# Down products batch by batch, and the last group's queries between its down products

## The diff under test

The down products of a group go batch by batch, both experts of one batch after another, instead of expert by expert. The last group comes out of the loops of SyncE, TensorE, ScalarE and VectorE. In it the statistics are computed for one batch at a time, each once its two results are in X, and a batch's queries are computed with the results of the next batch between the steps of `turn`. TensorE has the first two batches' `turn_input`, `product` and the stack of the batch before them between the down products 4 to 7, and ScalarE takes one square root for each batch. The core of the diff:

```diff
@@ -934,11 +934,13 @@
             store_group(1)
             sp.wait_ge(fw_cast, 4)
             sp.dma_start(ff_dram, fb[:]).then_inc(x_out, 16)
-            with sp.Fori(2, GROUPS) as gi:
+            with sp.Fori(2, GROUPS - 1) as gi:
                 for j in range(GROUP):
                     store_stack((gi - 1) * GROUP + j - 1, 1 - j % 2)
                 store_group(gi)
-            for b in range(B - GROUP - 1, B):
+            for b in range(B - 2 * GROUP - 1, B):
+                if b == B - GROUP + 1:
+                    store_group(GROUPS - 1)
                 store_stack(b, b % 2)
             sp.wait_ge(x_out, 16 * (GROUPS + 1))
             for u in range(2):
@@ -957,7 +959,7 @@
                 last.then_inc(up_full, 1)
 
             def down_product(gi, m, first):
-                k, j = m // GROUP, m % GROUP
+                k, j = m % TOP_E, m // TOP_E
                 if first and m == 0:
                     pe.wait_ge(down_in, 32 * TOP_E)
                 pe.wait_ge(h_ready, gi * UPS + (k + 1) * FC + UR)
@@ -991,7 +993,7 @@
                                             stackq[u][:, r * H // 2 + h, :, :].rearrange("s d t -> s (d t)"), t["identb"][0:S, 0:S])
                     last.then_inc(st_full, 1)
 
-            def group(gi, queries, first=GROUP):
+            def group(gi, queries, first=GROUP, last=False):
 
                 for n in range(UPS + YS):
                     if n < UPS:
@@ -1006,12 +1008,20 @@
                             product(b, j % 2)
                         if j >= first and n == STACK_AT[j]:
                             turn_stack(b - 1, 1 - j % 2)
+                    for j in range(GROUP // 2):
+                        b = gi * GROUP + j
+                        if last and n == UPS + 4 + 2 * j:
+                            turn_input(b, j % 2)
+                        if last and n == UPS + 5 + 2 * j:
+                            product(b, j % 2)
+                            turn_stack(b - 1, 1 - j % 2)
 
             group(0, False)
             group(1, True, 1)
-            with pe.Fori(2, GROUPS) as gi:
+            with pe.Fori(2, GROUPS - 1) as gi:
                 group(gi, True, 0)
-            for j in range(GROUP):
+            group(GROUPS - 1, True, 0, True)
+            for j in range(GROUP // 2, GROUP):
                 b = B - GROUP + j
                 turn_input(b, j % 2)
                 product(b, j % 2)
@@ -1025,7 +1035,7 @@
                 act.wait_ge(up_full, gi * UPS + n + 1)
                 if f == 0:
 
-                    act.wait_ge(tmp_ready, gi * YS + k * GROUP + 1)
+                    act.wait_ge(tmp_ready, gi * YS + k + 4)
                 act.activation(hT[:, k, f, :], up[n % UR][:, 0:GT], ACT.Gelu_apprx_tanh, bias=t["b1"][:, n:n + 1]).then_inc(h_ready, 1)
 
             def copy_turned(b, u):
@@ -1043,14 +1053,16 @@
                     act.activation(qT[u][:, r * H // 2:(r + 1) * H // 2, :],
                                    pt[r][0:STACK, 0:H // 2 * S].rearrange("k (h s) -> k h s", s=S), ACT.Copy).then_inc(st_copied, 1)
 
-            def deviation(gi):
-                act.wait_ge(var_done, gi)
-                act.activation(sd[:], var[:], ACT.Sqrt, bias=t["ln_eps"][:]).then_inc(std_done, 1)
-
-            def group(gi, queries, first=GROUP):
+            def deviation(n, a=0, z=GROUP):
+                act.wait_ge(var_done, n)
+                act.activation(sd[:, a:z], var[:, a:z], ACT.Sqrt, bias=t["ln_eps"][:]).then_inc(std_done, 1)
+
+            def group(gi, queries, first=GROUP, last=False):
                 for n in range(UPS + YS):
                     if n < UPS:
                         gelu(gi, n)
+                    if last and n == STACK_AT[-1]:
+                        deviation(GROUPS, 0, 1)
                     if queries and n == DEVIATION_AT:
                         deviation(gi)
                     for j in range(GROUP):
@@ -1070,11 +1082,13 @@
             act.activation(pair[:], pair[:], ACT.Exp).then_inc(pair_exp, 1)
             group(0, False)
             group(1, True, 1)
-            with act.Fori(2, GROUPS) as gi:
+            with act.Fori(2, GROUPS - 1) as gi:
                 group(gi, True, 0)
-            deviation(GROUPS)
+            group(GROUPS - 1, True, 0, True)
             for j in range(GROUP):
                 b = B - GROUP + j
+                if j:
+                    deviation(GROUPS + j, j, j + 1)
                 copy_turned(b, j % 2)
                 copy_mid(b - 1, 1 - j % 2)
                 copy_stack(b - 1, (b - 1) // 2, 1 - j % 2)
@@ -1097,23 +1111,23 @@
         def _(dve):
             nm, qc, sc = Chain(dve, stat_chain, g.passed), Chain(dve, chain), Chain(dve, split_chain)
 
-            def statistics(gi):
-
-                nm.loop(gi - 1, 0, STAT_LINKS)
-                for j in range(GROUP):
-                    dve.bn_stats(st[:, j, :], t["X"][:, (gi - 1) * GROUP + j, :]).then_inc(stat, 1)
-                dve.wait_ge(stat, gi * GROUP)
+            def statistics(n, b, a=0, z=GROUP):
+
+                nm.loop(n - 1, 0, STAT_LINKS)
+                for j in range(a, z):
+                    dve.bn_stats(st[:, j, :], t["X"][:, b + j, :]).then_inc(stat, 1)
+                dve.wait_ge(stat, b + z)
                 stand_alone(dve, g.passed)
 
...
+                nm.link(dve.tensor_tensor(var[:, a:z], st[:, a:z, 2], st[:, a:z, 5], ALU.add))
...
                                          op1=ALU.add).then_inc(var_done, 1)
-                dve.wait_ge(std_done, gi)
-                nm.link(dve.reciprocal(rstd[:], sd[:]))
+                dve.wait_ge(std_done, n)
+                nm.link(dve.reciprocal(rstd[:, a:z], sd[:, a:z]))
 
             def quantize(b, j, step):
 
@@ -1161,32 +1175,39 @@
                     dve.tensor_tensor(stackq[u][:, :, :, TERMS - 1], res[:].rearrange(heads, h=H), mid[u][:],
                                       ALU.subtract).then_inc(parts, 1)
 
-            def turn(b, j, behind):
+            def turn(b, j, behind, between=None):
 
                 for step in range(FRONT + 1):
+                    if between and step == 3:
+                        result(GROUPS - 1, between)
+                    if between and step == 6:
+                        result(GROUPS - 1, between + 1)
                     quantize(b, j, step)
                     if behind and step > 1:
                         split(b - 1, 1 - j % 2, step - 2)
                 if behind:
                     split(b - 1, 1 - j % 2, BACK - 1)
 
+            def result(gi, m):
+                k, j = m % TOP_E, m // TOP_E
+                b = gi * GROUP + j
+                dve.wait_ge(ey_full, gi * YS + m + 1)
+
+                dve.wait_ge(x_done, gi * YS + m + 1)
+                dve.tensor_tensor(tmp[m % 2][:], yp[m % YR][0:S, 0:D], t["b2"][:, k, :], ALU.add).then_inc(tmp_ready, 1)
+                dve.wait_ge(tmp_ready, gi * YS + m + 6)
+                dve.wait_ge(x_done, gi * YS + m + 2)
+                dve.scalar_tensor_tensor(out=t["X"][:, b, :], in0=tmp[m % 2][:], scalar=t["rw"][:, k, bass.ds(b, 1)],
+                                         in1=t["X"][:, b, :], op0=ALU.mult, op1=ALU.add).then_inc(x_done, 1)
+
             def results(gi):
                 for m in range(YS):
-                    k, j = m // GROUP, m % GROUP
-                    b = gi * GROUP + j
-                    dve.wait_ge(ey_full, gi * YS + m + 1)
-
-                    dve.wait_ge(x_done, gi * YS + m + 1)
-                    dve.tensor_tensor(tmp[m % 2][:], yp[m % YR][0:S, 0:D], t["b2"][:, k, :], ALU.add).then_inc(tmp_ready, 1)
-                    dve.wait_ge(tmp_ready, gi * YS + m + 6)
-                    dve.wait_ge(x_done, gi * YS + m + 2)
-                    dve.scalar_tensor_tensor(out=t["X"][:, b, :], in0=tmp[m % 2][:], scalar=t["rw"][:, k, bass.ds(b, 1)],
-                                             in1=t["X"][:, b, :], op0=ALU.mult, op1=ALU.add).then_inc(x_done, 1)
+                    result(gi, m)
 
             def queries(gi, behind):
 
                 dve.wait_ge(x_done, gi * YS + 2)
-                statistics(gi)
+                statistics(gi, (gi - 1) * GROUP)
                 for j in range(GROUP):
                     turn((gi - 1) * GROUP + j, j, behind or j > 0)
 
@@ -1217,10 +1238,16 @@
             queries(1, False)
             cast_weights(0, 2, 3)
             results(1)
-            with dve.Fori(2, GROUPS) as gi:
+            with dve.Fori(2, GROUPS - 1) as gi:
                 queries(gi, True)
                 results(gi)
-            queries(GROUPS, True)
+            queries(GROUPS - 1, True)
+            for m in range(2):
+                result(GROUPS - 1, m)
+            for j in range(GROUP):
+                dve.wait_ge(x_done, (GROUPS - 1) * YS + 2 * j + 4)
+                statistics(GROUPS + j, B - GROUP, j, j + 1)
+                turn(B - GROUP + j, j, True, 2 * j + 2 if j < GROUP - 1 else None)
             for step in range(BACK):
```

(19 more changed lines are left out.)

## What the kernel has to compute

```python
# experts: two chosen for all rows
h = jax.nn.gelu(jnp.einsum('nd,kdf->knf', x, w1s) + b1s[:, None, :])   # up products
y = jnp.einsum('knf,kfd->knd', h, w2s) + b2s[:, None, :]               # down products
x = x + jnp.einsum('nk,knd->nd', rw, y)
# queries of the head attention, from layernorm(x)
s = jnp.maximum(jnp.max(jnp.abs(x), axis=-1, keepdims=True) / 127.0, EPS)
q = jnp.clip(jnp.round(x / s), -127.0, 127.0)
q = jnp.einsum('bnc,oc->bno', q, qw) * (s * sw[:, 0]) + bq
```

## Baseline

| what | before |
|---|---|
| median time of 3 runs | 3216.75 us |
| the profiled execution's own time | 3221.87 us |
| its span | 3220.1 us |
| mean granted TensorE clock | 0.96 of full speed |
| TensorE busy | 2917.4 us (91%) |
| VectorE busy | 1978.0 us (61%) |
| ScalarE busy | 1648.3 us (51%) |

### One profiled run, no edit

The page is one execution under the profiler, slowest core; times in us unless marked ns, Lnnn a source line. Parts: engine busy times, 40 slices in busy tenths (PEclk is TensorE's granted clock), DMA queues, the critical chain, the costliest instruction groups (busy, mean ns, idle before and its releaser), DMA issues. The chain is left out here.

```text
span 3220.1 us, 78844 instructions
## 1 busy us (share of the span) xinstructions
PE 2917.4 (91%) x29424; PEld 1971.1 (61%) x29424; DVE 1978.0 (61%) x5707; ACT 1648.3 (51%) x2573; POOL 714.0 (22%) x818
## 2 busy tenths in 40 slices
PE   3699969988999995899999999999999999999967
PEld 2466646666666663466666666666666666666645
DVE  3477888882444445565656566665656666565758
ACT  2455535542243443455556565555556555555567
POOL 0010101110000002322323232232323233232227
PEclk6899989987999997999999999999999999999989
DMA  2555535532011012545354444535354453535321
GB/s 65 179 193 197 198 132 205 190 114 94 22 46 30 25 32 80 142 108 133 87 134 103 118 125 113 130 92 134 98 124 118 114 129 96 139 89 130 79 66 42
DMA packets 117024, 358.03 MB, mean 111 GB/s; under 512 B 12019, under 2 KB 43695, under 8 KB 108335
## 3 DMA queue, kind: packets, MB, share of 16 engines
q1 hardware_dynamic: 116782, 354.37, 39.2%
HBM read 143.82 MB, written 68.55 MB: 66 GB/s over the span
## 5 line engine op out<-in xcount | busy, mean ns | idle before, releaser
L1699 DVE TENSOR_REDUCE block_max<-front 100x1 f32<-100x512 f32 (+1 forms) x1536 | 961.2, 653 | 686.2 <-PE front L1469 682.2
L1627 ACT ACTIVATE probs<-hs 128x800 f32<-128x800 f32 (+1 forms) x768 | 619.9, 837 | 100.4 <-PE hs L1505 98.5
L1469 PE MATMUL front<-k_stack,hq_stack 96*100 96x512 bf16 (+1 forms) x1536 | 511.2, 377 | 20.4 <-DVE block_max L1699 13.9
L1676 POOL TENSOR_TENSOR k_rest<-k_rest,k_parts 128x512 f32<-128x512 f32 (+1 forms) x192 | 211.3, 1101 | 1174.2 <-ACT k_parts L1608 1173.3
L1505 PEld LDWEIGHTS hs<-hq_stack,k_stack 99*128 99x128 bf16 x6144 | 355.9, 98 | 104.8 <-ACT probs L1627 12.4
L1505 PE MATMUL hs<-hq_stack,k_stack 99*128 99x100 bf16 x6144 | 404.2, 207 | 3.3 <-ACT probs L1627 2.1
L1457 PE MATMUL front<-wvT,hctxT 128*128 128x256 f32 x1536 | 383.7, 393 | 3.8 <-ACT k_rest L1606 2.2
L1452 PE MATMUL front<-hctxT,wkT 128*128 128x512 f32 (+1 forms) x768 | 358.9, 591 | 20.2 <-DMA hctxT<-context_turned 16.1
L1612 ACT ACTIVATE values<-front 128x512 f32<-128x512 f32 x192 | 114.6, 597 | 462.8 <-PE front L1457 462.8
L1521 PE MATMUL hacc<-probs,values 128*17 128x100 f32 x12288 | 345.8, 251 | 6.1 <-ACT probs L1627 5.6
L1521 PEld LDWEIGHTS hacc<-probs,values 128*17 128x17 f32 x12288 | 247.1, 97 | 164.6 <-issue 136.3
(11 more groups left out here) (274 smaller groups left out, 3356.6 us busy)
## 6 DMA issues: line engine op xcount, KB each, us to landing
k_stack<-k_parts SPq DMA_DIRECT2D x384, 361.0 KB, 7.0
context_turned<-ctxT SPq DMA_DIRECT2D x32, 1444.0 KB, 6.9
hctxT<-context_turned SPq DMA_DIRECT2D x32, 1444.0 KB, 11.2
ctx<-in_ctx_dram SPq DMA_DIRECT2D x32, 1408.0 KB
mask<-in_mask_BxSxS_ff_dram SPq DMA_DIRECT2D x32, 564.1 KB
q_stacks<-q_stackT SPq DMA_DIRECT2D x32, 300.0 KB, 2.6
hq_stack<-q_stacks SPq DMA_DIRECT2D x64, 150.0 KB, 2.2
W<-in_L_ffn_w_dram SPq DMA_DIRECT2D x4, 1024.0 KB, 6.0
```

The costliest lines, as they stand in the source:

```text
L1469: last = pe.matmul(r[0:S, 0:m], QS[u][0:STACK, h, :], KS[u][0:STACK, h, c:c + m], start=True, stop=not masked)
L1627: act.activation(pr[v % PRS][0:WIDTH[j], :, :], sc[v % 2][0:WIDTH[j], :, 0:HQ * S], ACT.Exp).then_inc(e_done, 1)
L1676: pool.tensor_tensor(rest, rest, kparts[:, 0, k, c:c + z], ALU.subtract).then_inc(mid_done, 1)
L1699: dve.tensor_reduce(bmax[:, h, n:n + 1], r[0:S, 0:BLOCKS[n][1]], AX.X, ALU.max).then_inc(free[i % RING], 1)
```

## A guess before measuring

Experts' stage nearly all bound by TensorE, its down products unchanged, so only the tail moves: batch 31 starts at 1244.0 instead of 1241.02, giving 3216.75 + 3.0 = 3219.8 us, range 3213 to 3226.

## Measured

About level: a run takes 0.17% more time than it did.

| what | before | with the change |
|---|---|---|
| median time of 18 runs each | 3217.03 us | 3221.56 us |
| span of the profiled execution | 3220.1 us | 3219.0 us |
| TensorE busy | 2917.4 us | 2914.3 us |
| VectorE busy | 1978.0 us | 1982.1 us |

The medians are 4.5 us apart. The ratio of the runs is 1.0017 (95% interval 1.0009 to 1.0024, which is 2.9 to 7.7 us): the change makes the kernel slower. The profiled execution with the change is 1.1 us shorter than that of before, so the two spans alone would mislead. They have to be cut into stretches that the change touches or leaves alone. The marks are the first up product of the experts' stage, the first down product of its last group, and the first work of the stage after it (a memset of `hctxT`).

What follows compares the result with a forecast made beforehand.

Steps and rivals of the forecast that it cites:

- The tail: Experts' stage, last group's down products to next stage: 3 us longer with the change, and next stage takes the shift over.
- this whole path: Last group: batch 29's root behind batch 27's stack copy, its transposes behind down product 5; TensorE then waits; the same repeats.
- the wait for the root: Batch 29's root follows batch 27's stack copy (1.56 us) near 1220 us; its queries start at 1220.7.
- almost 4 us of pause: TensorE before down product 6, which needs product 4's result, coming 1.4 us into batch 29's queries: idle almost 4 us.
- the same coupling: Stack of 29 copied 4.1 us after 1239.2, root and reciprocal 0.7 us; batch 31 starts at 1244.0 instead of 1241.02.
- the new order of the down products: Experts' stage on TensorE: changes neither number nor length of down products; two take 7.07 us.
- Between batches 29 and 30: Last group's queries: batch 29 starts at 1220.7, stack of 28 is copied by 1232.3, batch 30 starts at 1233.0.
- a risk of some 4 us: TensorE after its pause: a lower clock would add some 4 us; not in the forecast time.
- Between batches 30 and 31: Last group's queries: batch 30 takes 4.1 us and two results at 1.05 us, ends 1239.2; batch 31 starts 1244.0.
- the four pieces: Tail's steps: batch 29 at 1220.7, batch 30 at 1233.0, batch 31 at 1244.0, next stage 15.2 us after the fourth batch.
- The other side: Tail: square roots find slots early, TensorE never stands still; about 10 us go, 3207 us; faster by over 0.2% 0.12.

## Looking back

### Why the prediction was right

**The result.** The forecast was 3219.8 us, 3 us slower, most likely within 0.2%; measured were 3221.56 us, by the medians 4.5 us slower, by the ratio 0.17% (interval 0.09% to 0.24%, so more than 0.2% is not excluded). The tail, the stretch from the last group's first down product to the next stage, was what the forecast was about: it grew by 3.03 us in the traces, against a forecast of 3.0. The remaining 1.5 us have no stretch of their own that shows them. Of the code that the change leaves alone, the stretch ahead of the experts' stage was 4.5 us shorter in the trace with the change and the stretch behind the tail 0.4 us longer, so such differences come without the change, and the interval of the ratio reaches down to 2.9 us.

**The main cause.** The change overlaps statistics and queries with down products, but puts the square root of each next batch behind the stack copy of the batch before it in ScalarE's list. That copy waits for transposes that TensorE does behind a later down product. So VectorE waited 5.8, 5.3 and 2.0 us for three roots, its results came late, and TensorE stood still for 3.75 us before the seventh of the eight down products (number 6, counted from 0). The forecast had this whole path: the wait for the root, almost 4 us of pause before that product, and the same coupling once more for the next batch. With only the root moved ahead of the stack copy, the tail fell from 64.6 to 54.5 us and the kernel took 3210.36 us, which is 0.21% less than before (interval 0.12% to 0.30%). The overlap is worth about 7 us of tail by itself; the order of ScalarE's list costs 10 us, the clock behind TensorE's pause included, and the difference is the loss of 3. The other end of the same link tells the same: with the stacks' transposes one down product earlier on TensorE and ScalarE's list as in the change, the first of the three waits was 3.7 us, the tail 60.7 us and the kernel took 3217.8 us.

**The order of the down products and the loop's last round.** The forecast gave no time to the new order of the down products and none to writing the last group out behind the loops. With these two alone, and the tail as before, the kernel took 3216.97 us, against 3216.68 us for the one before (ratio 1.000, interval 0.9991 to 1.0009).

**The chain, step by step**, in us behind the last group's first down product (the forecast's times less 1194.71, those of the trace less 1190.14):

| start of the queries of | forecast | measured | before |
|---|---|---|---|
| batch 29 | 26.0 | 25.6 | 38.1 |
| batch 30 | 38.3 | 39.2 | 42.2 |
| batch 31 | 49.3 | 49.6 | 46.3 |
| next stage | 64.5 | 64.6 | 61.5 |

The column of before is 1232.80, 1236.87, 1241.02 and 1256.25 us in its timeline less 1194.71. Batch 29 starts 12.5 us earlier than before, and batch 31 still 3.3 us later. The gain is there at first and is given back through two rounds of the same wait.

**Two terms were mis-sized, in opposite directions.** Between batches 29 and 30 the forecast had 12.3 us, and the trace shows 13.6. The forecast had no term for TensorE's clock, which fell after the pause. The windows of the kernel with the change, for down product 5 and what follows it up to the pause, the pause, and three pieces of down products 6 and 7:

```profile
core 0: us, PE busy (x) PEld busy (x) DVE busy (x) ACT busy (x) POOL busy (x), PEclk, DMA share, GB/s
1209.30:1213.90 4.60, 4.60 (x37) 3.68 (x35) 0.19 (x2) 1.51 (x3) 0.00 (x0) 1.00 0.01 3
1213.90:1217.60 3.70, 0.03 (x1) 0.00 (x0) 1.90 (x7) 1.51 (x3) 0.00 (x0) 1.00 0.28 83
1217.60:1220.40 2.80, 2.72 (x8) 2.01 (x9) 2.77 (x10) 0.00 (x0) 0.00 (x0) 0.63 0.00 0
1220.40:1223.00 2.60, 2.60 (x12) 1.80 (x11) 2.42 (x7) 0.00 (x0) 1.04 (x1) 0.74 0.00 0
1223.00:1226.60 3.60, 3.60 (x21) 2.78 (x19) 0.45 (x4) 1.28 (x2) 0.00 (x0) 1.00 0.00 0
```

The columns are the stretch, its length, then for each engine the busy time and the instructions, the granted clock of TensorE and the share of the DMA engines. The clock is 1.00 (2.4 GHz) up to the end of the pause, 0.63 and 0.74 on average in the next two stretches, which is a mix of that level and 1.2 GHz, and 1.00 again from 1223 us. Down product 6 took 5.36 us where number 5 took 3.66 us, so 1.7 us went there, more than the 1.3 us that lacked. The forecast named this as a risk of some 4 us and left it out of the sum. With the pause down to 0.28 us in the kernel with the root first, the clock stayed at 1.00 and the same product took 3.67 us; with the stack turned one down product earlier the pause was 1.00 us, the clock stayed at 1.00 and the product took 3.67 us as well. The Trainium skill, on its page "TensorE: Matmul & The Clock Gate", in "What's actually happening", says that the throttled state is the default and that activity releases it. By that rule, the trace agrees: the lower clock shows behind 3.70 us in which TensorE was busy for 0.03 us, and it is gone again after down product 6.

Between batches 30 and 31 the forecast had 11.0 us and the trace shows 10.4. The forecast counted 1.05 us for each result (the addition of a down product to X) that is set between the steps of the queries. Batch 30's queries with two results took 5.71 us (1229.38 to 1235.09), and without results 4.1 us, so a result cost 0.8 us. In the chain as a whole the four pieces missed by -0.4, +1.3, -0.6 and -0.2 us, in the order of the table, and add up to 0.1 us; that the tail came out so close is luck, the order of events is not.

**The other side.** The forecast's way to 3207 us was that the roots find their slots early. That did not happen in this kernel, but the experiment with the root ahead of the copy did this, but for a pause of 0.28 us, and came to 3210.36 us; the tail shrank by 7.1 us, not by 10. Batch 31 started 6.8 us earlier than before there, not about 10. The rows of that kernel name 3.3 us of VectorE's time on the way: its wait for batch 29's root, 1.26 us where its other waits for a root took 0.36 us, because the root still stands behind another copy of ScalarE; a wait of 0.97 us for the query product of batch 28, which stands on TensorE behind down product 5; and the statistics of batches 30 and 31, from their first operation to the first of the queries, which took 2.96 and 2.97 us where those of batch 28 took 2.23 us. That these are what lacks is an estimate from the rows; no run took them away.

### What to carry to other kernels

When work is moved between other work, draw for each engine its list in order and follow every semaphore to what stands ahead of its signal on the engine that gives it. The late instruction's own row can show no wait, as the root's here, because its engine is busy with what stands ahead; the wait shows at its consumer. A tiny operation (0.3 us) at the wrong place of a third engine's list took back all of the overlap. A pause on TensorE can cost twice, as the one of 3.75 us did here: the pause itself, and 1.7 us by the slower clock behind it.

### What was not expected of the hardware

The first small addition of each batch's statistics that ran beside GpSimd's copy took as long as that copy. In the rows of the kernel with the change, `msum_c` of 100x1 elements starts at 1207.86 and lasts 0.97 us, ending at 1208.83; the copy of `q_stack` starts at 1207.82 and ends at 1208.86. For batch 28 in the same kernel it took 0.16 us with no copy beside it, and before, on 100x4 elements, 0.17 us. The same happened at batches 30 and 31 (0.94 and 0.96 us beside copies of 1.04 us), and in the kernel with the square root moved ahead of the stack copy (0.97, 0.94 and 0.96 us). The Trainium skill, on its page "SBUF — State Buffer", in "SBUF: two separate sides", says that a VectorE operation with two SBUF inputs and a GpSimd operation that reads SBUF contend for a shared pair of ports, which the one that starts first holds for its whole length. By that rule, the trace agrees: the copy starts 0.04 us ahead of the addition, and the two end within 0.03 us. In the change these 0.8 us lie inside VectorE's waits for the roots, which came only when the stack copies had ended, and cost nothing. In the kernel with the root first the additions of batches 30 and 31 have no such wait behind them, and each lengthens the statistics by some 0.7 us, by the rows; no run here took the copy away, so what it costs there was not measured.
